# A graph layer on one core: ScalarE's transfers moved to SyncE's queue, stores in 256 KB pieces

## The chip, the cores and the metric

The kernel runs on one core of a Trainium2 chip. The metric is device time in microseconds (us) of one execution; lower is better. All numbers are in float32 unless a row says otherwise.

## The reference, cut to what matters

```python
h   = relu(layernorm(x))                          # x: 50000 x 128
m   = relu(concat(h[src], h[dst], edge_attr) @ Wm1 + bm1)   # 25000 edges, edge_attr: 32 wide
m   = relu(m @ Wm2 + bm2)
agg = segment_sum(m, dst, num_segments=50000)     # dst is sorted
u   = relu(concat(h, agg) @ Wu1 + bu1)
out = x + h + (u @ Wu2 + bu2)
```

## The kernel before, in words

Two parts follow each other, and each of the five engines has its program for both written out by hand, with semaphores between them. No planner orders anything: on each engine the order is that of the code.

**First part, 49 steps (STEPS).** Step s takes 512 edges (W) and 1024 nodes, that is two groups of 512 nodes. GpSimd gathers the rows of x at the edges' ends with 8 indirect DMAs of 128 rows (L368) into one of four buffers. VectorE makes the statistics of the step's ends (L454) and of the next step's nodes (L445), a chain of small instructions from `pair` (L466) to `shift` (L496), with the square root of it made by ScalarE (`root`, L591, read by the reciprocal L480); it adds x + h (L505) and the last bias b_out (L511), and normalises the ends (L519). ScalarE normalises the nodes (L596, eight per step), and moves what TensorE has summed out of PSUM: h of the ends (`relu_ends`, L603), h of the nodes (`relu_nodes`, L610), W_uh h + b_u1 (`w_h`, L615), the two layers of the message (m1t L619, m2t L623) and the messages (L634). TensorE transposes (ends L709, nodes L718) and multiplies (edges L731, ends L735 and L737, W_uh L725, the second layer L741, W_ua L756). All messages stay in SBUF.

Two results of the first part go to DRAM: W_uh h + b_u1 (`hu_scratch`) and x + h + b_out (`xh_scratch`), two groups each per step. ScalarE issues both, two steps late: in its step s it stores step s - 2, one transfer of 512 KB for each (L273, L278), in the middle of normalising the nodes, right ahead of m2t. At the beginning of its step s, right ahead of `root`, it also issues the load of the nodes of step s + 2 (L259, 512 KB) and of the edge attributes of step s + 1 (L268, 64 KB). ScalarE's program runs as a loop of four steps a turn (`run_steps`) for steps 4 to 43 and is written out for the rest. Both buffers that are stored (`ht`, `xh_o`) have two halves, one for even and one for odd steps; one semaphore per half (`s_sto`) counts both stores, and `relu_nodes` and x + h wait for it before they write a half again.

SyncE loads weights, indices and the first four steps' nodes and edges, then works on the early units: for the first groups of nodes, which have many edges, a part of the sum over edges is made within the first part by TensorE (L748) and added to `hu_scratch` by VectorE (L534). There are 11 such units of four steps; SyncE loads the group (L330) and stores it again (L332). Then it waits for the last gathers and loads the first four groups for the second part (L145, L148).

**Second part, 98 groups of 512 nodes.** One-hot matrices (L883, or ScalarE's L946 and L953) sum the messages per node on TensorE (L985, L986, high and low parts of the messages by L937 and L853); VectorE adds W_uh h (L906), ScalarE applies relu (L970), TensorE multiplies with W_out (L1019), VectorE adds x + h + b_out (L917), and SyncE loads and stores 256 KB per group for each of three tensors.

Of the kernel before, what the change touches and what calls it, by code (L numbers as in the profile page):

```python
# [18 lines left out]
STEPS = -(-E // W)  # L19
# [30 lines left out]
def at_least(s, k):  # L50

    return not isinstance(s, int) or s >= k


def below(s, k):

    return not isinstance(s, int) or s < k


def build(nc, x, ends, dst_rows, dst_cols, edge_t, wm1, bm1, wm2, bm2, wu1, bu1, wu2, bu2, out):  # L60
    with ExitStack() as ctx:
# [6 lines left out]
        def sem(name):  # L68
            return ctx.enter_context(nc.semaphore(name))
# [46 lines left out]
        s_hus, s_hu = sem("wh_summed"), sem("wh_ready")  # L116
        s_m1, s_m2, s_msg = sem("m1_summed"), sem("m2_summed"), sem("msg_summed")
        s_m1t, s_m2t, s_msgs = sem("m1t_ready"), sem("m2t_ready"), sem("msgs_ready")
        s_sto = [sem(f"scratch_stored{i}") for i in range(2)]

        s_early = sem("early_tiles_moved")
        s_emsg, s_ehot = sem("early_messages"), sem("early_onehots")
# [86 lines left out]
        with ExitStack() as one:  # L209
# [57 lines left out]
            def load_edges(eng, s, slot):  # L267
                eng.dma_start(edge[:, slot], edge_t[:, bass.ds(s * W, W)]).then_inc(s_ed[slot], 16)  # L268

            def store_hu(eng, s, half):  # L270
                eng.wait_ge(s_htn, 2 * (s + 1))
                eng.wait_ge(s_hu, 2 * (s + 1))
                eng.dma_start(hu_d[bass.ds(2 * s, 2)].rearrange("g p f -> p g f"), ht[:, half, 2:4]  # L273
                              ).then_inc(s_sto[half], 16)

            def store_xh(eng, s, half):
                eng.wait_ge(s_xh, 2 * (s + 1))
                eng.dma_start(xh_d[bass.ds(2 * s, 2)].rearrange("g p f -> p g f"), xh_o[:, half]  # L278
                              ).then_inc(s_sto[half], 16)

            def sync_1(sp):
                sp.dma_start(ends_all[:], ends).then_inc(s_idx, 16)
                sp.dma_start(rows_i[:], dst_rows).then_inc(s_ext, 16)

                load_nodes(sp, 0, 0)
                sp.dma_start(dst_i[:], dst_cols).then_inc(s_ext, 16)
                sp.dma_start(b_m1[:], bm1).then_inc(s_w, 16)
                sp.dma_start(b_m2[:], bm2).then_inc(s_w, 16)
                sp.dma_start(b_u1[:], bu1).then_inc(s_w, 16)

                sp.wait_ge(s_pre, 3)
                for a in range(2):
                    sp.dma_start(ext_d[a].rearrange("(q k) -> q k", k=2), ext[:, a, :]).then_inc(s_ext, 16)
                load_nodes(sp, 1, 1)
                load_edges(sp, 0, 0)
                sp.wait_ge(s_ext, 64)
                for a in range(2):
                    sp.dma_start(ext_all[:, a, :], ext_d[a].partition_broadcast(P)).then_inc(s_ext, 16)
                for to, of in ((w_src, wm1[0:D]), (w_dst, wm1[D:2 * D]), (w_edge, wm1[2 * D:2 * D + DE]), (w_msg, wm2),
                               (w_ua, wu1[D:2 * D])):  # L300
                    sp.dma_start(to[:], of).then_inc(s_w, 16)
                load_edges(sp, 1, 1)
                load_nodes(sp, 2, 2)
                load_edges(sp, 2, 2)
                load_nodes(sp, 3, 3)
                load_edges(sp, 3, 3)
                for to, of in ((w_uh, wu1[0:D]), (w_out, wu2), (b_out, bu2)):
                    sp.dma_start(to[:], of).then_inc(s_w, 16)

                sp.wait_ge(s_pre, TABLE)  # L310
                sp.dma_start(rng_d, rng_i[:]).then_inc(s_rng, 16)
                sp.wait_ge(s_rng, 16)
                sp.dma_start(ranges[:], rng_d.rearrange("(o g) c -> o (g c)", o=1)).then_inc(s_rng, 16)
                sp.dma_start(early_d, early_i[0:len(EARLY)]).then_inc(s_early, 16)
                sp.wait_ge(s_early, 16)
                at = 0
                for n, rows in itertools.groupby(range(len(EARLY)), lambda g: EARLY[g]):
                    rows = list(rows)
                    sp.dma_start(early[0:1, at:at + n * len(rows)].rearrange("o (g c) -> o g c", c=n),
                                 early_d[rows[0]:rows[-1] + 1, 0:n].rearrange("(o g) c -> o g c", o=1)  # L320
                                 ).then_inc(s_early, 16)
                    at += n * len(rows)


                for half in range(2):
                    sp.wait_ge(s_sto[half], 64)
                for unit, g in enumerate(GROUP_OF):
                    if unit:
                        sp.wait_ge(s_est, 16 * unit)
                    sp.dma_start(hu_e, hu_d[g]).then_inc(s_eld, 16)  # L330
                    sp.wait_ge(s_eadd, unit + 2)
                    sp.dma_start(hu_d[g], hu_e).then_inc(s_est, 16)  # L332


                for half in range(2):
                    sp.wait_ge(s_sto[half], 32)
                for t in range(8):

                    sp.wait_ge(s_last[t], 16)
                sp.wait_ge(s_esum, 1 + 4 * UNITS)  # L340
                sp.wait_ge(s_est, 16 * UNITS)
                for g in range(4):
                    load_hu(sp, g, g)
                    load_xh(sp, g, g)
                store_hu(sp, STEPS - 1, (STEPS - 1) % 2)
                store_xh(sp, STEPS - 1, (STEPS - 1) % 2)

            def gpsimd_1(pool, tiles):
                pool.iota(base_i[:], [[0, 1]], base=0, channel_multiplier=W).then_inc(s_cst, 1)
# [82 lines left out]
            def vector_1(dve, tiles):  # L432
# [103 lines left out]
                def body(s, slot, use):  # L536
# [11 lines left out]
                    def between(i):  # L548
                        if i < 8 and below(s, STEPS - 1):
                            stat_of_nodes(s + 1, after, i)  # L550
                        if i == 8 and at_least(s, 1):
                            dve.wait_ge(s_za, 2 * s)
                            if at_least(s, 3):
                                dve.wait_ge(s_sto[prev % 2], 64 * use + 32 * ((slot - 1) // 2))
                        if i in (8, 9) and at_least(s, 1):
                            x_plus_h(s - 1, prev, i - 8)
                        if i >= 10 and at_least(s, 1):
                            if not at_least(s, 2):
                                dve.wait_ge(s_w, 16 * 11)
                            add_b_out(s - 1, prev, i - 10)  # L560
# [23 lines left out]
            def scalar_1(act, tiles):  # L584
# [19 lines left out]

                def relu_nodes(s, slot, use):
                    if at_least(s, 2):
                        act.wait_ge(s_sto[slot % 2], 64 * use + 32 * (slot // 2))
                    for q in range(2):
                        act.wait_ge(s_trn, 2 * s + q + 1)
                        act.activation(ht[:, slot % 2, 2 + q, :], p_tr[2 + q][:], ACT.Relu).then_inc(s_htn, 1)  # L610
# [25 lines left out]

                def body(s, slot, use):
                    prev = (slot - 1) % 4
                    if at_least(s, 2) and below(s, STEPS - 2):
                        act.wait_ge(s_xs, 2 * (s - 1))  # L640
                        load_nodes(act, s + 2, (slot + 2) % 4)
                    if at_least(s, 3):
                        act.wait_ge(s_m1, s - 2)
                        load_edges(act, s + 1, (slot + 1) % 4)
                    root(s)
                    if at_least(s, 2):
                        w_h(s - 2, slot, 1)
# [4 lines left out]
                        early_message(s, slot, use)  # L652
                    normalise(s, slot, range(8, 12))
                    if at_least(s, 2):
                        store_hu(act, s - 2, slot % 2)
                        store_xh(act, s - 2, slot % 2)
                        m2t_of(s - 2)
                    normalise(s, slot, range(12, 16))
                    if at_least(s, 1):
# [5 lines left out]
                        tiles.begin()  # L665
                        act.wait_ge(s_early, 16 * (1 + len(set(EARLY))))

                run_steps(act, STEPS - 1, 4, STEPS - 3, 4, body)


                z = STEPS - 1
# [3 lines left out]
                m1t_of(z - 2)  # L675
                w_h(z - 1, prev, 0)
                normalise(z, slot, range(8, 12))
                store_hu(act, z - 2, prev2 % 2)
                store_xh(act, z - 2, prev2 % 2)
                m2t_of(z - 2)  # L680
                relu_ends(z - 1, prev)
                w_h(z - 1, prev, 1)
# [5 lines left out]
                m2t_of(z - 1, p_early)  # L688
                relu_ends(z, slot)
                msgs_of(z - 1)  # L690
                store_hu(act, z - 1, prev % 2)
                store_xh(act, z - 1, prev % 2)
                m1t_of(z)
                w_h(z, slot, 0)
                m2t_of(z, p_early)
# [116 lines left out]
        with ExitStack() as two:  # L812
# [7 lines left out]

            def sync_2(sp):
                for half in range(2):
                    sp.wait_ge(s_sto[half], 32 * ((STEPS + 1 - half) // 2))

                def store(g, slot):
                    sp.wait_ge(s_fin, g + 1)
# [49 lines left out]
            def vector_2(dve, tiles):  # L876
# [31 lines left out]
                def finish(g, slot, use):  # L908
                    dve.wait_ge(s_o, g + 1)
                    dve.wait_ge(s_ldx[slot], 16 * use + 16)  # L910
                    if at_least(g, 4):
                        dve.wait_ge(s_out[slot], 16 * use)
                    elif not at_least(g, 1):

                        for half in range(2):
                            dve.wait_ge(s_sto[half], 32 * ((STEPS + 1 - half) // 2))
                    dve.tensor_tensor(out_o[:, slot, :], p_out[slot][:], xh_i[:, slot, :], ALU.add).then_inc(s_fin, 1)  # L917

                def body(g, slot, use):
# [172 lines left out]
```

## Time and profile before

| | us |
|---|---|
| three runs: median (lowest to highest) | 791.87 (789.97 to 792.49) |
| span of the profiled execution, core 0 (the page gives no time around it) | 883.6 |
| TensorE matmul busy | 725.5 (82%) |
| VectorE busy | 678.5 (77%) |
| ScalarE busy | 627.6 (71%) |
| GpSimd busy | 534.3 (60%) |
| mean granted clock of TensorE | 0.982 |

Busy time is the time in which an engine's instructions ran; issuing a DMA, branches and registers don't count. The first part reaches to about 642 us of the span, the second takes the rest. Matmuls' ends are modelled, so a busy TensorE need not be at its peak. In the rows below PE is TensorE, PEld its weight loads, DVE VectorE, ACT ScalarE, POOL GpSimd and SP SyncE; a q behind the engine marks its sequencer, which issues DMAs. "remote" is a release that the trace attributes to no instruction, "issue" is time in which an engine waited for nothing that the trace shows.

### The profile page before, as it was taken

What the parts mean: (1) busy time and instruction counts of PE and PEld (TensorE: products, weight loads), DVE (VectorE), ACT (ScalarE), POOL (GpSimd) and SP (SyncE); (2) the same over time, 40 slices, a digit from 0 to 9 for tenths busy, and PEclk for the clock granted to TensorE, in tenths of its full rate; (3) what the DMA queues carried; (4) which work ended last, traced back from release to release, by engine and by line L of the source; (5) the groups of instructions that cost most, each with busy time, mean ns of one, the idle gap of its engine ahead of it and who ended that gap; (6) DMA issues with size and microseconds to landing.
All of it is one profiled execution on the core that took longest, in us unless ns stands there. A gap on an engine that the chain in (4) does not pass through costs nothing.

```text
span 883.6 us, 18308 instructions
## 1 busy us (share of the span) xinstructions
PE 725.5 (82%) x3154; PEld 426.7 (48%) x3155; DVE 678.5 (77%) x2304; ACT 627.6 (71%) x1434; POOL 534.3 (60%) x740
## 2 busy tenths in 40 slices
PE   0168878877888798888788888888999999999897
PEld 0034434433344443344443434444477878777765
DVE  3275877757768778777787777778779999898886
ACT  0247767756677777767777767768688889888885
POOL 7736666664756666666666666662067766665553
PEclk9999998998999999999999999999999999999999
DMA  6415655554555556565556555554567999999998
GB/s 153 104 60 183 202 177 201 193 168 153 169 187 182 198 193 217 169 190 193 188 192 217 192 170 190 186 197 151 198 212 214 293 330 344 348 351 347 351 348 305
DMA packets 102924, 190.34 MB, mean 215 GB/s; under 512 B 15481, under 2 KB 16892, under 8 KB 102896
## 3 DMA queue, kind: packets, MB, share of 16 engines
q1 hardware_dynamic: 49824, 87.46, 29.4%
q10 hardware_dynamic: 40528, 76.89, 24.1%
q0 software_dynamic: 12544, 25.72, 11.4%
q14 instruction: 22, 0.18, 0.1%
q8 instruction: 6, 0.10, 0.0%
HBM read 110.13 MB, written 79.87 MB: 215 GB/s over the span
## 4 chain that ended last, share of the span: by engine, by line
PE 24%; ACT 20%; issue 18%; DVE 15%; another core or an unknown queue 9%; ACTq 6%; DMA 4%; DVEq 2%; POOLq 1%; POOL 1%; SPq 0%
ACT zn L596 6%; PE bank L985 4%; PE bank L1019 4%; DVE xg L519 3%; PE bank L986 3%; PE bank L725 2%; PE bank L709 2%; DVE bn L454 2%; PE bank L756 2%; ACT m2t L623 2%; ACT ht L603 2%; PE bank L718 2%; DVE bn L445 2%; ACT dist L946 2%
## 5 line engine op out<-in xcount | busy, mean ns | idle before, releaser
L368 POOL DMA_INDIRECT xg<-x_in,hu_i x392 | 387.8, 989 | 213.7 <-remote 63.6
L853 POOL TENSOR_TENSOR low<-msgs,high 128x128 fp32r<-128x128 f32 x259 | 128.6, 509 | 107.7 <-ACT high L937 104.7
L596 ACT ACTIVATE zn<-xn,shift,rstd 128x128 f32<-128x128 f32 x392 | 160.2, 482 | 6.2 <-DVE rstd L492 4.6
L725 PE MATMUL bank<-ht,w_uh 128*128 128x512 f32 x196 | 112.0, 654 | 62.5 <-ACT ht L615 42.0
L985 PE MATMUL bank<-hot,low 128*128 128x512 f32 x259 | 116.8, 451 | 10.5 <-POOL low L853 3.8
L883 DVE TENSOR_SCALAR hot<-node,dst_f,minus_base 128x512 fp32r<-128x512 f32 x185 | 103.9, 598 | 11.4 <-issue 5.6
L1019 PEld LDWEIGHTS bank<-w_out,u_t 128*128 128x128 f32 x784 | 99.3, 191 | 13.8 <-issue 6.1
L519 DVE TENSOR_SCALAR xg<-xg,rstd,shift 128x128 f32<-128x128 f32 x392 | 105.7, 348 | 0.1
L1019 PE MATMUL bank<-w_out,u_t 128*128 128x128 f32 x784 | 105.0, 277 | 0.2 <-ACT u_t L970 0.2
L986 PE MATMUL bank<-hot,high 128*128 128x512 f32 x259 | 103.0, 398 | 0.0
L615 ACT ACTIVATE ht<-bank,b_u 128x512 f32<-128x512 f32 x98 | 67.2, 686 | 44.5 <-remote 23.1
L725 PEld LDWEIGHTS bank<-ht,w_uh 128*128 128x128 f32 x196 | 32.4, 198 | 133.3 <-issue 123.5
L445 DVE BATCH_NORM_STATS2 bn<-xn 128x6 f32<-128x128 f32 x392 | 94.2, 275 | 0.0
L603 ACT ACTIVATE ht<-bank 128x512 f32<-128x512 f32 x98 | 53.4, 591 | 51.4 <-remote 47.3
L709 PE MATMUL bank<-ident,xg 128*128 128x128 f32 x392 | 63.0, 293 | 26.5 <-issue 13.4
L480 DVE RECIPROCAL r<-sd 128x16 f32<-128x16 f32 (+1 forms) x50 | 12.5, 251 | 92.9 <-ACT sd L591 48.0
L454 DVE BATCH_NORM_STATS2 bn<-xg 128x6 f32<-128x128 f32 x392 | 81.0, 273 | 3.4 <-issue 3.2
L718 PE MATMUL bank<-ident,zn 128*128 128x128 f32 x392 | 53.0, 279 | 33.7 <-issue 33.7
L709 PEld LDWEIGHTS bank<-ident,xg 128*128 128x128 f32 x392 | 45.7, 147 | 71.5 <-issue 39.7
L937 ACT ACTIVATE high<-msgs 128x128 fp32r x259 | 70.2, 297 | 13.9 <-issue 12.3
L906 DVE TENSOR_TENSOR hu_i<-bank,hu_i 128x512 f32<-128x512 f32 x98 | 66.7, 681 | 14.2 <-PE bank L986 12.3
L718 PEld LDWEIGHTS bank<-ident,zn 128*128 128x128 f32 x392 | 47.1, 144 | 57.6 <-issue 56.7
(89 smaller groups left out, 1216.4 us busy)
## 6 DMA issues: line engine op xcount, KB each, us to landing
hu_i<-hu_scratch SPq DMA_DIRECT2D x98, 256.0 KB, 4.4
xh_i<-xh_scratch SPq DMA_DIRECT2D x98, 256.0 KB, 4.5
out<-xh_o SPq DMA_DIRECT2D x97, 256.0 KB, 4.4
hu_scratch<-ht ACTq DMA_DIRECT2D x48, 512.0 KB
xh_scratch<-xh_o ACTq DMA_DIRECT2D x48, 512.0 KB
xn<-x_in ACTq DMA_DIRECT2D x44, 512.0 KB
xg<-x_in,hu_i POOLq DMA_INDIRECT x392, 4.0
edge<-edge_t_in ACTq DMA_DIRECT2D x45, 64.0 KB
```

Source lines behind the costliest of these rows:

```text
L368: pool.indirect_dma_start(xg[:, slot, t, :], None, x, bass.IndirectOffsetOnAxis(ap=ends_all[:, s, t:t + 1], axis=0), engine_sem=s_made).th ...
L445: return dve.bn_stats(bn[:, slot % 2, 8 + t, :], xn[:, slot, t, :])
L519: ins = dve.tensor_scalar(xg[:, slot, t, :], xg[:, slot, t, :], rstd[:, half, t:t + 1], shift[:, half, t:t + 1], ALU.mult, ALU.add)
L596: ins = act.activation(zn[:, slot % 2, t - 8, :], xn[:, slot, t - 8, :], ACT.Relu, bias=shift[:, slot % 2, t:t + 1], scale=rstd[:, slot % ...
L709: ins = pe.transpose(p_tr[q][:, j * P:(j + 1) * P], xg[:, slot, 4 * q + j, :], ident[:])
L718: ins = pe.transpose(p_tr[2 + q][:, j * P:(j + 1) * P], zn[:, slot % 2, 4 * q + j, :], ident[:])
L725: pe.matmul(p_hu[:], w_uh[:], ht[:, slot % 2, 2 + n, :], start=True, stop=True).then_inc(s_hus, 1)
L853: return pool.tensor_tensor(low[:, at, :], msgs[:, k, :], high[:, at, :].bitcast(F32), ALU.subtract)
L883: return dve.tensor_scalar(hot[:, at, :], node[:], dst_f[:, bass.ds(k, 1)], minus_base[:, bass.ds(g, 1)], ALU.subtract, ALU.is_equal)
L985: pe.matmul(to, low[:, at, :], hot[:, at, :], start=start, stop=False, skip_group_check=True)
L986: return pe.matmul(to, high[:, at, :], hot[:, at, :], start=False, stop=stop, skip_group_check=True)
L1019: ins = pe.matmul(to[:, j * D:(j + 1) * D], u_t[:, slot % 2, j * P:(j + 1) * P], w_out[:], start=True, stop=True)
```

## The change

SyncE's program for the steps is written out, and takes ScalarE's transfers: in step s it loads the nodes of s + 2 and the edges of s + 1 behind the same waits as before, stores the early unit, stores W_uh h of step s - 2's second group and step s - 1's first, then x + h + b_out of step s - 1, and loads the next early unit. Each store is one group, 256 KB, and waits only for that group. The semaphore for both kinds of store becomes two (`s_sth`, `s_stx`), so `relu_nodes` waits for W_uh h's stores alone, and x + h for its own. ScalarE's loop now covers steps 4 to 47. The loads ahead of the second part stand behind the stores of step 47.

```diff
@@ stores
-            def store_hu(eng, s, half):
-                eng.wait_ge(s_htn, 2 * (s + 1))
-                eng.wait_ge(s_hu, 2 * (s + 1))
-                eng.dma_start(hu_d[bass.ds(2 * s, 2)].rearrange("g p f -> p g f"), ht[:, half, 2:4]
-                              ).then_inc(s_sto[half], 16)
-            def store_xh(eng, s, half):
-                eng.wait_ge(s_xh, 2 * (s + 1))
-                eng.dma_start(xh_d[bass.ds(2 * s, 2)].rearrange("g p f -> p g f"), xh_o[:, half]
-                              ).then_inc(s_sto[half], 16)
+            def store_hu(sp, s, n):
+                sp.wait_ge(s_hu, 2 * s + n + 1)
+                sp.dma_start(hu_d[2 * s + n], ht[:, s % 2, 2 + n, :]).then_inc(s_sth[s % 2], 16)
+            def store_xh(sp, s, n):
+                sp.wait_ge(s_xh, 2 * s + n + 1)
+                sp.dma_start(xh_d[2 * s + n], xh_o[:, s % 2, n, :]).then_inc(s_stx[s % 2], 16)
@@ sync_1
-                for half in range(2):
-                    sp.wait_ge(s_sto[half], 64)
-                for unit, g in enumerate(GROUP_OF):
+                def early_load(unit):
                     if unit:
                         sp.wait_ge(s_est, 16 * unit)
-                    sp.dma_start(hu_e, hu_d[g]).then_inc(s_eld, 16)
+                    else:
+                        for half in range(2):
+                            sp.wait_ge(s_sth[half], 64)
+                    sp.dma_start(hu_e, hu_d[GROUP_OF[unit]]).then_inc(s_eld, 16)
+                def early_store(unit):
                     sp.wait_ge(s_eadd, unit + 2)
-                    sp.dma_start(hu_d[g], hu_e).then_inc(s_est, 16)
-                for half in range(2):
-                    sp.wait_ge(s_sto[half], 32)
+                    sp.dma_start(hu_d[GROUP_OF[unit]], hu_e).then_inc(s_est, 16)
+                for s in range(1, STEPS):
+                    if 2 <= s < STEPS - 2:
+                        sp.wait_ge(s_xs, 2 * (s - 1))
+                        load_nodes(sp, s + 2, (s + 2) % 4)
+                    if 3 <= s < STEPS - 1:
+                        sp.wait_ge(s_m1, s - 2)
+                        load_edges(sp, s + 1, (s + 1) % 4)
+                    if s >= 8 and s % 4 == 0:
+                        early_store(s // 4 - 2)
+                    if s >= 2:
+                        store_hu(sp, s - 2, 1)
+                    store_hu(sp, s - 1, 0)
+                    for n in range(2):
+                        store_xh(sp, s - 1, n)
+                    if s >= 5 and s % 4 == 1 and s // 4 <= UNITS:
+                        early_load(s // 4 - 1)
+                z = STEPS - 1
+                store_hu(sp, z - 1, 1)
...
+                for half in range(2):
+                    sp.wait_ge(s_sth[half], 64)
+                    sp.wait_ge(s_stx[half], 64)
                 for g in range(4):
                     load_hu(sp, g, g)
                     load_xh(sp, g, g)
-                store_hu(sp, STEPS - 1, (STEPS - 1) % 2)
-                store_xh(sp, STEPS - 1, (STEPS - 1) % 2)
+                for n in range(2):
+                    store_xh(sp, z, n)
+                for n in range(2):
+                    store_hu(sp, z, n)
@@ scalar_1
                 def relu_nodes(s, slot, use):
                     if at_least(s, 2):
-                        act.wait_ge(s_sto[slot % 2], 64 * use + 32 * (slot // 2))
+                        act.wait_ge(s_sth[slot % 2], 64 * use + 32 * (slot // 2))
...
-                    if at_least(s, 2) and below(s, STEPS - 2):
-                        act.wait_ge(s_xs, 2 * (s - 1))
-                        load_nodes(act, s + 2, (slot + 2) % 4)
-                    if at_least(s, 3):
-                        act.wait_ge(s_m1, s - 2)
-                        load_edges(act, s + 1, (slot + 1) % 4)
                     root(s)
...
-                        store_hu(act, s - 2, slot % 2)
-                        store_xh(act, s - 2, slot % 2)
                         m2t_of(s - 2)
...
-                run_steps(act, STEPS - 1, 4, STEPS - 3, 4, body)
+                run_steps(act, STEPS - 1, 4, STEPS - 1, 4, body)
```

## Rows read from the trace of the kernel before

**Rows 1.** The waits of ScalarE: for whom, us in total, times, longest.

```profile
ACT ht L603 <- remote: 47.3, 26, 2.8
...
ACT ht L615 <- remote: 23.1, 13, 2.9
...
ACT m1t L619 <- remote: 10.2, 8, 2.2
```

**Rows 2.** ScalarE in order of time: start, us, line, operation, count [idle before].

```profile
608.13 0.31 ACT L591 ACTIVATE sd<-var,eps 128x16 f32<-128x16 f32 x1
...
611.94 0.48 ACTq L278 DMA_DIRECT2D xh_scratch<-xh_o  x1
...
613.48 0.67 ACT L623 ACTIVATE m2t<-bank,b_m 128x512 f32<-128x512 f32 x1
...
618.11 0.31 ACT L591 ACTIVATE sd<-var,eps 128x16 f32<-128x16 f32 x1
```

**Rows 3.** TensorE in order of time, four transposes of ends.

```profile
54.10 2.14 PE L709 MATMUL bank<-ident,xg 128*128 128x128 f32 x8 [1.68 <-DVE xg L519]
...
603.55 1.12 PE L709 MATMUL bank<-ident,xg 128*128 128x128 f32 x8
...
613.16 0.66 PE L709 MATMUL bank<-ident,xg 128*128 128x128 f32 x4
...
631.26 1.09 PE L709 MATMUL bank<-ident,xg 128*128 128x128 f32 x8
```

**Rows 4.** GpSimd: the page's group of gathers, busy and mean ns, idle before.

```profile
L368 POOL DMA_INDIRECT xg<-x_in,hu_i x392 | 387.8, 989 | 213.7 <-remote 63.6
```

**Rows 5.** GpSimd in order of time, three gathers.

```profile
3.61 1.13 POOL L368 DMA_INDIRECT xg<-x_in,hu_i  x1 [0.86 <-DMA hu_i<-ends_in]
...
5.05 0.95 POOL L368 DMA_INDIRECT xg<-x_in,hu_i  x1 [0.30 <-issue]
...
56.51 0.95 POOL L368 DMA_INDIRECT xg<-x_in,hu_i  x1 [12.02 <-PE bank L709]
```

**Rows 6.** Five engines in order of time, the tail of the first part.

```profile
621.82 0.48 ACTq L278 DMA_DIRECT2D xh_scratch<-xh_o  x1
...
622.71 0.67 SPq L148 DMA_DIRECT2D xh_i<-xh_scratch  x1
...
624.04 1.63 DVE L454 BATCH_NORM_STATS2 bn<-xg 128x6 f32<-128x128 f32 x8
...
624.99 0.69 ACT L615 ACTIVATE ht<-bank,b_u 128x512 f32<-128x512 f32 x1
...
629.18 1.10 PE L741 MATMUL bank<-m1t,w_msg 128*128 128x512 f32 x2
...
631.23 1.08 ACT L610 ACTIVATE ht<-bank 128x512 f32<-128x512 f32 x2 [2.19 <-DMA xh_scratch<-xh_o]
...
632.94 1.16 PE L756 MATMUL bank<-w_ua,m2t 128*128 128x128 f32 x8 [0.59 <-ACT m2t L623]
...
646.16 0.69 DVE L906 TENSOR_TENSOR hu_i<-bank,hu_i 128x512 f32<-128x512 f32 x1 [9.18 <-PE bank L986]
```

**Rows 7.** ScalarE and VectorE in order of time, one early step.

```profile
84.91 0.67 ACT L615 ACTIVATE ht<-bank,b_u 128x512 f32<-128x512 f32 x1
...
89.50 0.69 ACTq L273 DMA_DIRECT2D hu_scratch<-ht  x1
...
90.25 0.69 ACT L623 ACTIVATE m2t<-bank,b_m 128x512 f32<-128x512 f32 x1 [0.87 <-issue]
...
93.81 0.60 ACT L610 ACTIVATE ht<-bank 128x512 f32<-128x512 f32 x1
...
95.14 0.31 ACT L591 ACTIVATE sd<-var,eps 128x16 f32<-128x16 f32 x1 [0.25 <-issue]
...
95.48 0.25 DVE L480 RECIPROCAL r<-sd 128x16 f32<-128x16 f32 x1 [1.27 <-ACT sd L591]
```

**Rows 8.** The waits at both ends of the way from root to transposes.

```profile
ACT sd L591 <- issue: 15.9, 28, 1.2
...
PE bank L709 <- DVE xg L519: 13.0, 24, 1.7
```

**Rows 9.** The page's DMA issues: count, KB each, us to landing.

```profile
hu_i<-hu_scratch SPq DMA_DIRECT2D x98, 256.0 KB, 4.4
```

**Rows 10.** Busy time by stretch (PE, PEld, DVE, ACT, POOL), clock, DMA share, GB/s.

```profile
100.00:600.00 500.00, 413.85 (x1555) 205.59 (x1554) 377.04 (x1561) 354.17 (x776) 323.47 (x327) 0.98 0.57 188
...
650.00:883.00 233.00, 219.74 (x1274) 172.87 (x1272) 211.06 (x368) 194.37 (x484) 137.37 (x317) 1.00 0.94 321
```

More of the change, by code:

```diff
@@ L118, in build @@
         s_m1t, s_m2t, s_msgs = sem("m1t_ready"), sem("m2t_ready"), sem("msgs_ready")
-        s_sto = [sem(f"scratch_stored{i}") for i in range(2)]
+        s_sth = [sem(f"hu_stored{i}") for i in range(2)]
+        s_stx = [sem(f"xh_stored{i}") for i in range(2)]
         s_early = sem("early_tiles_moved")
@@ L553, in between @@
                             if at_least(s, 3):
-                                dve.wait_ge(s_sto[prev % 2], 64 * use + 32 * ((slot - 1) // 2))
+                                dve.wait_ge(s_stx[prev % 2], 64 * use + 32 * ((slot - 1) // 2))
                         if i in (8, 9) and at_least(s, 1):
@@ L677, in scalar_1 @@
                 normalise(z, slot, range(8, 12))
-                store_hu(act, z - 2, prev2 % 2)
-                store_xh(act, z - 2, prev2 % 2)
                 m2t_of(z - 2)
@@ L690, in scalar_1 @@
                 msgs_of(z - 1)
-                store_hu(act, z - 1, prev % 2)
-                store_xh(act, z - 1, prev % 2)
                 m1t_of(z)
@@ L822, in sync_2 @@
                 for half in range(2):
-                    sp.wait_ge(s_sto[half], 32 * ((STEPS + 1 - half) // 2))
+                    sp.wait_ge(s_sth[half], 32 * ((STEPS + 1 - half) // 2))
+                    sp.wait_ge(s_stx[half], 32 * ((STEPS + 1 - half) // 2))
                 def store(g, slot):
@@ L915, in finish @@
                         for half in range(2):
-                            dve.wait_ge(s_sto[half], 32 * ((STEPS + 1 - half) // 2))
+                            dve.wait_ge(s_stx[half], 32 * ((STEPS + 1 - half) // 2))
                     dve.tensor_tensor(out_o[:, slot, :], p_out[slot][:], xh_i[:, slot, :], ALU.add).then_inc(s_fin, 1)
```

## The prediction

> **What bounds the kernel now.** I read the slices first (the first 28 are the step loop, the last 11 the second part), then the waits by engine, then the timeline of single steps, and the chain of waits last. Except for the loads ahead of the second part, the whole change lies in the 49 steps of the first, so I look there.
>
> The profiled execution spans 883.57 us and the page tells no time around it; the runs' median is 791.87. So the profiled one is 91.7 us longer, and I first ask where. ScalarE's waits whose release the trace puts down to no instruction: the three largest rows sum to 47.3 + 23.1 + 10.2 = 80.6 us [rows 1]. All three are waits for TensorE's results; the timeline shows TensorE's own instructions running on meanwhile. After the last gather such waits are gone, and the steps take 618.11 - 608.13 = 9.98 us [rows 2]. TensorE's first transposes of step 0 stand at 54.10 and those of step 48 at 631.26 [rows 3]: 577.2 us for 48 steps, 12.02 each. If the 91.7 us lie in these steps alone, an unprofiled step takes (577.2 - 91.7) / 48 = 10.11 us. That agrees with the 9.98, so I take the steps after the last gather as the picture of the runs, and 791.87 as the base. Any time that a run has around its span would make the step still shorter.
>
> In that picture no engine has much room. TensorE goes from one step's transposes of ends to the next in 613.16 - 603.55 = 9.61 us without a stop [rows 3]. GpSimd needs 8 gathers per step at 0.989 us each [rows 4] and 0.30 us between two [rows 5], 10.31 us; it runs up to four buffers ahead and eats that lead up. Its own total is 3.61 (its first start) + 392 x 1.289 + 12.02 (the stop at 56.51) = 521.0 us; from VectorE's statistics of the last gathered step at 624.04 to the end are 259.5 us more [rows 4 to 6]. That floor is 780.5 us, so the change can gain 11.4 us at most, and each us around the span takes one off that.
>
> **The change part by part.**
>
> *Four issues leave ScalarE's queue in each step.* They take about 0.4 us each in its sequencer (0.69 for the one at 89.50, 0.48 at 611.94) [rows 2, 7]. They cost the engine nothing where its sequencer is ahead: at 611.94 the second store is issued while four normalisations run, and m2t follows them at 613.48 without a gap; the root at 618.11 has none either [rows 2]. They do cost where the sequencer is not ahead: m2t waits 0.87 us for an issue at 90.25 and the root 0.25 us at 95.14 [rows 7]. Over the profile, the root (L591, right behind the two loads) waits 15.9 us in 28 places [rows 8]; the first, 0.7 us at the start, has no transfer before it, so 15.2 us, or 0.31 us per step. That is all that SyncE can take off ScalarE.
>
> Is it on the path? VectorE's reciprocal waits for that root (1.27 us at 95.48) [rows 7], and from it follow scale and shift, the normalised ends, and TensorE's transposes. TensorE there waits 13.0 us in 24 places [rows 8]; this is the only place where an earlier root makes TensorE earlier, and TensorE is the engine that has no room. The price of the edit therefore lies between 0 (TensorE never waits there in a plain run, as in the long row of instructions after 603.55) and 24 x 0.31 = 7.4 us (each of the waits is shorter by the mean gap). The transposes of a step come in two halves, and one earlier root serves both, so I take half of it, **3.7 us**.
>
> *A rule on this.* The rows show issues lying mostly under running instructions [rows 2]. The Trainium skill, "DMA: Bandwidth & Descriptors", section "Issuing engines are not separate DMA queues", says that moving transfers to another engine saves only the sequencer's time to start them, usually small beside the transfer. By that rule the steps would give 0; it is the second case below.
>
> *The same issues on SyncE.* Written out, each step costs it four stores, one load of nodes, one of edges, and every fourth step one early load and one early store: 6.5 issues of 0.4 to 0.7 us each, as SyncE's own at 622.71 was at the longest [rows 6], 2.6 to 4.6 us of some 10. It has no arithmetic, so this hides. In order, it now waits: for x + h of step s-2 (before the nodes of s+2), for m1 of s-3, for the early unit's sum, for W_uh h of s-2 and of s-1, and for x + h + b of s-1. Behind each wait stand the next step's loads. The nodes of s+2 are issued once VectorE has added b for step s-2, in its step s-1; before, ScalarE issued them in its step s. VectorE reads them in its step s+1. So they come earlier, not later, and I cost that at 0. If SyncE were held up by a whole step, they would still have the lead that they have now.
>
> *Stores by group.* Number of bytes and row length (2 KB) stay; 98 transfers more. W_uh h of a step's first group leaves a step earlier, x + h likewise. The latest is W_uh h's second group, issued after ScalarE's first L615 of the step, 84.91 + 0.67, while ScalarE overwrites the buffer at 93.81 [rows 7]: 8.2 us. Landing of 256 KB takes 4.4 us at the median [rows 9]. Cost 0; the range of this is from 0 to the slower case below. ScalarE's old pair of 512 KB stores left a margin too: only one wait of 2.2 us falls on them, in the tail.
>
> *The tail.* Before, the eight loads for the second part went out up to 622.71, and ScalarE's last x + h store at 621.82 landed beside them only at about 631.2; L610 waited 2.19 us for it [rows 6]. Now that buffer's stores are gone by then and L610 can start at 629.04. TensorE then does m2 (L741, 629.18 + 1.10) and the last transposes (631.26 + about 0.95), so msg can start at 632.2 instead of 632.94 [rows 3, 6]: **0.7 us**, the rest is taken back by TensorE's order. The eight loads now wait for ScalarE's L615 at 624.99 + 0.69, so they go out at 625.7 to 629.5 and land by 634; VectorE wants the first sum at 646.16 [rows 6]. Cover of 12 us, cost 0. The two last x + h stores leave earlier and the end of the second part is unchanged: its DMA engines are busy 94% [rows 10] with the same bytes.
>
> Sum: 791.9 - 3.7 - 0.7 = **787.5 us**, on the median. In the profiled execution the same would be about 4 to 15 us off 883.6, as there are more of ScalarE's gaps in it.
>
> **The rivals.**
>
> *Nothing moves.* TensorE's 9.61 us and GpSimd's 10.31 us set the step, and ScalarE's freed time becomes waiting. For it: no gap at 618.11 [rows 2]. Against: the gaps at 90.25 and 95.14, in a step in which VectorE waited 1.27 us for ScalarE [rows 7]. Time: 791.9, or 791.2 with the tail.
>
> *The whole floor.* With ScalarE's sequencer free, jitter goes too and the steps run until GpSimd's gathers bound them: 780.5 us plus what lies around the span. For it: 15.2 us of gaps is more than enough. Against: TensorE has only 0.5 us per step to give, and only where it waits.
>
> *Slower: the second group's store lands too late.* Place: ScalarE's L610 (h of nodes into the buffer), which waits for W_uh h of step s-2; the store is now issued by SyncE behind the nodes, the edges and, in every fourth step, the early unit's store, all in one queue. It decides once landing takes more than 8.2 us. For it: the 9.4 us at 621.82, behind 2 MB of loads. Against: ahead of it stand at most 0.8 MB, and DMA is busy 57% in the steps [rows 10]. Price if it is as late as 9.4 us in the 11 steps with an early store: 11 x 1.2 = 13 us, 805 us; if only half as late, 798. The Trainium skill, same page, section "Measured (HBM→SBUF, 128 partitions, SWDGE, issued from GpSimd)", wants transfers of at least 1 MiB and so speaks for this rival, as halving adds fixed cost per transfer. The 4.4 us of the 256 KB loads are this case's number.
>
> **How the numbers follow.** Forecast (small gain) 0.45, nothing moves 0.32, whole floor 0.09, slower 0.14. A difference under 0.3% (2.4 us) is about what cannot be told from no change. The forecast's own range is 784 to 790.5; some 0.06 of it lies within 0.3%. Faster: 0.39 + 0.09 = 0.48. Same: 0.32 + 0.06 = 0.38. Slower: 0.14. The range goes from 780 (the floor) to 796 (a third of the slower case), leaving out about 0.15.
>
> **What would show it.** In the profile after: no transfer in ScalarE's queue; "issue" before L591 near 1 us in all instead of 15.9; the reciprocal's wait in total shorter by about as much; TensorE's wait for the normalised ends below 13.0 us; L610 with no wait for a DMA in the tail; about 6 issues per step on SyncE. If ScalarE's gaps are gone and TensorE's step is still 9.6 to 10.1 us, the second case holds. If L610 waits for a store, or VectorE for nodes, it is the slower one. I am wrong in the base if TensorE's late releases shrink or grow with the change: then they are not the profile's alone.

## The result, and the profile after

The changed kernel takes 772.27 us at the median (770.19 to 774.11), the kernel before 791.3 in the same series: ratio 0.9754, 95% interval 0.9733 to 0.9775. That is 19.0 us less, against 4.4 forecast; it lies below my range, and 8.2 us below the 780.5 us that I had called the floor.

The profiled execution of after took 774.11 us with a span of 772.4, so 1.7 us lie around a span. On its page, the span and the two groups that answer to [rows 3, 4]:

```profile
span 772.4 us, 18091 instructions
...
L391 POOL DMA_INDIRECT xg<-x_in,hu_i x392 | 388.6, 991 | 120.0 <-DMA xg<-x_in,hu_i 104.6
...
L720 PE MATMUL bank<-ident,xg 128*128 128x128 f32 x392 | 63.3, 286 | 20.8 <-DVE xg L542 20.6
```

GpSimd's idle time ahead of the gathers was 213.7 us in [rows 4], with "remote" as its largest part; it is now 120.0, of which 104.6 are the 0.30 us between one gather and the next. ScalarE's "remote" waits of [rows 1] have no counterpart in after. That alone shows nothing about the change: I had said that those waits belong to the profile of before alone. So I took a second profile of the unchanged kernel first, and from here on compare with that one.

> The kernel before, unchanged, for a second profiled execution. Theory P (the 91.7 us that the first profile was longer than its runs belong to that one execution): the span comes out within 5 us of 790, the 'remote' waits of ScalarE and the 12.02 us stop of GpSimd at the start are gone, and the waits that are left show where some 19 us lie against the changed kernel. Theory Q (this program is slowed by every profile): a span of 860 to 890 with the same 'remote' waits.

That execution took 791.93 us, span 790.2. Theory P stands: none of the "remote" waits is there, and the first profile (883.57) was a disturbed execution of the same program. First the line of ScalarE's square root in both kernels: count, ns of one (least, median, most), first and last start; below it what ended its idle time, and who waited for it (us, times). Before, second profile:

```profile
L591 ACT ACTIVATE sd<-var,eps x50: 299/308/318, 26.7 to 536.0; 128x16 f32<-128x16 f32 x48, 128x8 f32<-128x8 f32 x2
...
  issue: 20.1, 34
...
  DVE r L480: 58.5, 50
```

The same view of after:

```profile
L614 ACT ACTIVATE sd<-var,eps x50: 298/308/321, 26.3 to 517.6; 128x16 f32<-128x16 f32 x48, 128x8 f32<-128x8 f32 x2
...
  issue: 0.3, 1
...
  DVE r L503: 32.3, 38
```

There is one root per step, and one more at the start. From the first to the last are 509.3 us before and 491.3 after: 18.0 us, and the spans differ by 17.8. All of the gain lies between these two rows, in the steps; startup and second part give nothing. The 20.1 us of "issue" ahead of the root are gone, and VectorE's reciprocal waits 26.2 us less.

Before (second profile) in order of time, start and duration in us, [idle before]: the first transposes of ends, the front of one step, the last gather, and the last statistics and transposes of ends:

```profile
37.80 2.24 PE L709 MATMUL bank<-ident,xg 128*128 128x128 f32 x8 [1.76 <-DVE xg L519]
...
263.81 1.08 ACT L610 ACTIVATE ht<-bank 128x512 f32<-128x512 f32 x2
...
264.42 0.40 ACTq L259 DMA_DIRECT2D xn<-x_in  x1
264.99 0.35 ACTq L268 DMA_DIRECT2D edge<-edge_t_in  x1
265.46 0.31 ACT L591 ACTIVATE sd<-var,eps 128x16 f32<-128x16 f32 x1 [0.57 <-issue]
...
265.80 0.25 DVE L480 RECIPROCAL r<-sd 128x16 f32<-128x16 f32 x1 [1.26 <-ACT sd L591]
...
512.82 0.94 POOL L368 DMA_INDIRECT xg<-x_in,hu_i  x1 [0.30 <-DMA xg<-x_in,hu_i]
...
532.52 1.63 DVE L454 BATCH_NORM_STATS2 bn<-xg 128x6 f32<-128x128 f32 x8
...
539.66 1.10 PE L709 MATMUL bank<-ident,xg 128*128 128x128 f32 x8
```

The same places in the timeline of after:

```profile
37.51 2.24 PE L720 MATMUL bank<-ident,xg 128*128 128x128 f32 x8 [0.70 <-DVE xg L542]
...
212.65 1.07 ACT L633 ACTIVATE ht<-bank 128x512 f32<-128x512 f32 x2
213.60 0.31 ACT L614 ACTIVATE sd<-var,eps 128x16 f32<-128x16 f32 x1
...
213.95 0.25 DVE L503 RECIPROCAL r<-sd 128x16 f32<-128x16 f32 x1 [0.73 <-ACT sd L614]
...
217.94 0.94 SPq L277 DMA_DIRECT2D xh_scratch<-xh_o  x2
218.93 0.43 SPq L260 DMA_DIRECT2D xn<-x_in  x1
...
510.69 0.97 POOL L391 DMA_INDIRECT xg<-x_in,hu_i  x1 [0.30 <-DMA xg<-x_in,hu_i]
...
514.10 1.63 DVE L477 BATCH_NORM_STATS2 bn<-xg 128x6 f32<-128x128 f32 x8
...
521.32 1.09 PE L720 MATMUL bank<-ident,xg 128*128 128x128 f32 x8
```

Read the rows from 263.81 on in before, and from 212.65 on in after. In before the sequencer of ScalarE issues the load of the nodes while the engine still rectifies (L610 runs to 264.89), but the load of the edges comes out behind it, up to 265.34, and the root starts 0.57 us after the engine fell idle. In after the root follows the rectifier at once.

The other rows tell the rest. The first transposes of ends stand at 37.80 and 37.51, where the first profile had 54.10 [rows 3]. The gathers end at 513.76 before and 511.66 after, the same time to 2 us. But before takes its last statistics of ends at 532.52, 18.8 us after the last gather, and after at 514.10, 2.4 us after it. From there to the end of the span are 257.7 and 258.3 us. So before was late on its steps with the gathers waiting for it in the buffers; after runs close behind its gathers.

### The profile page after: what moved, and what is told of

The parts are those of the page before. It is cut to its first block, busy times and chain, and to the rows that moved or that the text cites. A ratio compares the mean times of both kernels' runs of the same rounds, so it can differ in the third digit from the quotient of the medians.

```text
span 772.4 us, 18091 instructions
## 1 busy us (share of the span) xinstructions
PE 701.1 (91%) x3154; PEld 420.8 (54%) x3155; DVE 674.9 (87%) x2304; ACT 619.1 (80%) x1434; POOL 537.0 (70%) x740
## 4 chain that ended last, share of the span: by engine, by line
PE 32%; DVE 18%; ACT 17%; issue 16%; DMA 9%; DVEq 3%; ACTq 2%; POOLq 1%; POOL 1%; SPq 0%
ACT zn L619 7%; DVE xg L542 6%; DMA xg<-x_in,hu_i 5%; PE bank L997 4%; PE bank L767 3%; PE bank L1031 3%; PE bank L998 3%; PE bank L742 3%; PE bank L746 3%; PE bank L729 3%; PE bank L759 3%; PE bank L720 3%; PE bank L736 2%; PE bank L748 2%; ACT ht L633 2%
## 5 line engine op out<-in xcount | busy, mean ns | idle before, releaser
L391 POOL DMA_INDIRECT xg<-x_in,hu_i x392 | 388.6, 991 | 120.0 <-DMA xg<-x_in,hu_i 104.6
L736 PE MATMUL bank<-ht,w_uh 128*128 128x512 f32 x196 | 105.1, 618 | 2.7 <-ACT ht L638 2.6
L642 ACT ACTIVATE m1t<-bank,b_m 128x512 f32<-128x512 f32 x49 | 33.7, 687 | 64.8 <-PE bank L748 64.8
L720 PE MATMUL bank<-ident,xg 128*128 128x128 f32 x392 | 63.3, 286 | 20.8 <-DVE xg L542 20.6
L720 PEld LDWEIGHTS bank<-ident,xg 128*128 128x128 f32 x392 | 43.5, 142 | 65.0 <-DVE xg L542 62.1
L638 ACT ACTIVATE ht<-bank,b_u 128x512 f32<-128x512 f32 x98 | 67.3, 687 | 10.1 <-PE bank L736 10.1
L997 PEld LDWEIGHTS bank<-hot,low 128*128 128x128 f32 x259 | 48.8, 188 | 44.3 <-issue 22.0
L929 DVE TENSOR_TENSOR xh_o<-bank,xh_i 128x512 f32<-128x512 f32 x98 | 66.7, 681 | 2.6 <-PE bank L1031 0.8
```

What stands on the lines that cost most here:

```text
L391: pool.indirect_dma_start(xg[:, slot, t, :], None, x, bass.IndirectOffsetOnAxis(ap=ends_all[:, s, t:t + 1], axis=0), engine_sem=s_made).th ...
L720: ins = pe.transpose(p_tr[q][:, j * P:(j + 1) * P], xg[:, slot, 4 * q + j, :], ident[:])
L736: pe.matmul(p_hu[:], w_uh[:], ht[:, slot % 2, 2 + n, :], start=True, stop=True).then_inc(s_hus, 1)
L997: pe.matmul(to, low[:, at, :], hot[:, at, :], start=start, stop=False, skip_group_check=True)
```

## The experiments

Theory A: each issue costs ScalarE time, wherever it stands. Theory B: the earlier and smaller stores give the gain. Theory C, formed after the first four kernels: only what stands ahead of the square root costs.

**Only the engine changed, stores as before.** The changed kernel's SyncE program, with the old stores in it:

```diff
-                    if s >= 2:
-                        store_hu(sp, s - 2, 1)
-                    store_hu(sp, s - 1, 0)
-                    for n in range(2):
-                        store_xh(sp, s - 1, n)
+                    if s >= 2:
+                        store_hu(sp, s - 2, s % 2)
+                        store_xh(sp, s - 2, s % 2)
```

> SyncE, written out, issues every transfer, but the stores stay as before: 512 KB each, one semaphore a half, both of step s - 2 in step s. Theory A (the gain is the time that the issues took of ScalarE): 770 to 776 us, the whole gain. Theory B (the gain is that W_uh h is stored earlier and in halves, so that ScalarE's rectifiers don't wait for the landing): 786 to 792 us. If both have a part, between them.

776.85 us, ratio 0.9813 (0.9785 to 0.9841): 14.7 of the 19.0 us. Ahead of the root "issue" is 0.3 us in all, as in after. The 4.6 us to the changed kernel stay open; what is known of them stands further down.

**Only the stores changed, ScalarE issues all.**

```diff
-                        store_hu(act, s - 2, slot % 2)
-                        store_xh(act, s - 2, slot % 2)
+                        store_hu(act, s - 2, slot % 2, 1)
+                    if at_least(s, 1):
+                        store_hu(act, s - 1, prev % 2, 0)
+                    if at_least(s, 2):
+                        for n in range(2):
+                            store_xh(act, s - 2, slot % 2, n)
```

> ScalarE issues every transfer as before, but the stores are the changed kernel's: 256 KB each, W_uh h and x + h on semaphores of their own, the first group of W_uh h a step earlier. It has two issues a step more on ScalarE. Theory A: no gain, 790 to 815 us, since 96 issues more stand in ScalarE's program. Theory B: 772 to 780 us.

792.41 us, ratio 1.0007 (0.9989 to 1.0025): no gain, so theory B falls as the cause. Theory A does not fare much better: 96 issues more on ScalarE, and no loss either. "Issue" ahead of the root is 19.6 us, as in before.

**Only the loads moved to SyncE.**

```diff
-                        load_nodes(act, s + 2, (slot + 2) % 4)
...
-                        load_edges(act, s + 1, (slot + 1) % 4)
+                for s in range(1, STEPS):
+                    if 2 <= s < STEPS - 2:
+                        sp.wait_ge(s_xs, 2 * (s - 1))
+                        load_nodes(sp, s + 2, (s + 2) % 4)
...
```

SyncE's work on the early units stands in the same loop here; ScalarE's stores are untouched.

> Only the two loads of a step go to SyncE; both stores stay on ScalarE as before. Theory A: about half of the gain, 779 to 785 us, as half of the issues leave ScalarE. Theory B: no gain, 788 to 792 us.

818.67 us, ratio 1.036 (1.0311 to 1.0408): slower by 27 us, which neither theory expected. Its largest wait of ScalarE, from the view of waits (us, times, longest):

```profile
ACT ht L625 <- DMA xh_scratch<-xh_o: 88.3, 43, 3.2
```

L625 is the rectifier that overwrites the buffer of W_uh h. One step of it in order of time:

```profile
275.69 0.37 SPq L259 DMA_DIRECT2D xn<-x_in  x1
...
276.06 0.41 ACTq L273 DMA_DIRECT2D hu_scratch<-ht  x1
...
276.56 0.43 ACTq L278 DMA_DIRECT2D xh_scratch<-xh_o  x1
...
283.48 1.08 ACT L625 ACTIVATE ht<-bank 128x512 f32<-128x512 f32 x2 [2.04 <-DMA xh_scratch<-xh_o]
```

SyncE issues the load as soon as VectorE has summed x + h, and that is when ScalarE issues its two stores: 1.5 MB are issued within 0.9 us. Both stores share one semaphore, so the rectifier waits for x + h too, 6.9 us after its issue. In before the load left at 264.42, some 4 us ahead of that step's stores, and the rectifier found its store landed. Two more runs took this apart.

**Loads on SyncE, and the new stores on ScalarE** (the edits of the last two together).

> The loads go to SyncE as in the run that came out at 818.67 us, but ScalarE's stores are now 256 KB each, with the first group of W_uh h a step earlier and W_uh h on a semaphore of its own. Theory D (that run was slower because the load, the store of W_uh h and that of x + h went out together, and ScalarE's rectifiers waited for the landing of both stores): 772 to 785 us, with no wait for a transfer ahead of the rectifiers. Its rival (SyncE's loads slow the step in some other way, for instance by a second hardware queue against the gathers): 805 to 820 us again.

783.25 us, ratio 0.9897 (0.9849 to 0.9946), and no wait for a transfer ahead of the rectifiers: theory D stands. Some 35 us lie between the two kernels, which differ in the stores alone. So the stores by group are worth nothing while the loads are ScalarE's, and some 35 us once SyncE issues the loads and ScalarE the stores. They differ from the old ones in three things at once: the size, the earlier first group, and a semaphore of their own for W_uh h; which of them it is was not tried. What this kernel lacks to 772 may be a wait of m2t for "issue", 16.5 us in 37 places, behind the four stores; no run shows that it costs this much.

The old stores need not collide either. In the run at 776.85, where SyncE issues everything, the load leaves behind them, and no rectifier of nodes waits for a transfer:

```profile
256.53 0.38 SPq L273 DMA_DIRECT2D hu_scratch<-ht  x1
256.95 0.47 SPq L278 DMA_DIRECT2D xh_scratch<-xh_o  x1
258.08 0.38 SPq L259 DMA_DIRECT2D xn<-x_in  x1
```

**The loads behind the root, all on ScalarE.** The kernel before, with one move:

```diff
-                    if at_least(s, 2) and below(s, STEPS - 2):
-                        act.wait_ge(s_xs, 2 * (s - 1))
-                        load_nodes(act, s + 2, (slot + 2) % 4)
-                    if at_least(s, 3):
-                        act.wait_ge(s_m1, s - 2)
-                        load_edges(act, s + 1, (slot + 1) % 4)
                     root(s)
                     if at_least(s, 2):
                         w_h(s - 2, slot, 1)
+                    if at_least(s, 2) and below(s, STEPS - 2):
+                        act.wait_ge(s_xs, 2 * (s - 1))
+                        load_nodes(act, s + 2, (slot + 2) % 4)
+                    if at_least(s, 3):
+                        act.wait_ge(s_m1, s - 2)
+                        load_edges(act, s + 1, (slot + 1) % 4)
+                    if at_least(s, 2):
                         m1t_of(s - 2)
```

> The kernel before with one move inside ScalarE's program: the two loads are issued behind the square root and one bias of W_uh h instead of ahead of them, where ScalarE next waits for TensorE anyway (0.76 us a step in the second profile of before). ScalarE still issues every transfer. Theory C (only the issues that stand ahead of the square root cost time, 0.55 us a step, because VectorE waits for the root): 772 to 779 us, most of the gain without SyncE. Theory A (each issue costs ScalarE time wherever it stands): 788 to 793 us.

772.59 us, ratio 0.9769 (0.9724 to 0.9815): the whole gain, without SyncE and with the old stores. This run decides for theory C. The front of one of its steps, in order of time:

```profile
250.71 0.40 ACTq L259 DMA_DIRECT2D xn<-x_in  x1
250.73 0.60 ACT L610 ACTIVATE ht<-bank 128x512 f32<-128x512 f32 x1
251.21 0.32 ACT L591 ACTIVATE sd<-var,eps 128x16 f32<-128x16 f32 x1
251.28 0.36 ACTq L268 DMA_DIRECT2D edge<-edge_t_in  x1
251.40 0.70 ACT L615 ACTIVATE ht<-bank,b_u 128x512 f32<-128x512 f32 x1
251.56 0.25 DVE L480 RECIPROCAL r<-sd 128x16 f32<-128x16 f32 x1 [0.86 <-ACT sd L591]
```

The sequencer runs ahead of its engine: it issues both loads, up to 251.64, while the engine works on the rectifier, the root and the bias, and behind them ScalarE waits for TensorE anyway.

**One load behind the root.** As above, but the load of the edges stays ahead.

> The kernel before with only the load of the nodes moved behind the square root and the bias of W_uh h; the load of the edges stays ahead of the root. It gives the size of one issue. Theory C1 (what counts is how long the issues hold the sequencer, here 0.75 us for the two and 0.35 for one): half of the gain, 779 to 784 us. Theory C2 (one issue still fits under the rectifier that runs at that time, only the second one comes out behind it): nearly the whole gain, 772 to 777 us.

773.22 us, ratio 0.9779 (0.9762 to 0.9795): theory C2. The front of a step of this kernel, in order of time:

```profile
252.53 1.07 ACT L610 ACTIVATE ht<-bank 128x512 f32<-128x512 f32 x2
253.07 0.36 ACTq L268 DMA_DIRECT2D edge<-edge_t_in  x1
253.55 0.31 ACT L591 ACTIVATE sd<-var,eps 128x16 f32<-128x16 f32 x1
```

The one issue ends at 253.43, under the rectifier that runs to 253.60, and the root follows at once. In before it is the second one that sticks out. In these runs an issue has no price by the piece; what counts is whether it ends before the engine needs the next instruction.

**Two needless issues put back into the changed kernel**, ahead of the root, or where the stores had been:

```diff
+                def extra(s):
+                    for n in range(2):
+                        act.dma_start(extra_d[bass.ds(2 * s + n, 1)].rearrange("g p f -> p (g f)"), w_uh[:, 0:16]
+                                      ).then_inc(s_extra, 16)
...
+                    extra(s)
                     root(s)
```

> The changed kernel, with two transfers a step more that nobody needs: 8 KB each, issued by ScalarE ahead of the square root. Theory C: they stand where before's loads stood, so the step becomes 0.5 to 0.6 us longer again and the time returns to 786 to 794 us. Rival (what counts is the bytes or the landing of the transfers, not the issue): 771 to 776 us.

787.14 us, ratio 0.9958 (0.9938 to 0.9979); on this chip before had 790.17 and the kernel with the loads behind the root 772.59, so two small issues ahead of the root give back 14.6 us of it. They wait for nothing, so it is the issuing that costs, and not the waits for x + h and m1 that stood ahead of before's loads. The view of its root's line, idle time ahead of it that ended with an issue:

```profile
  issue: 18.0, 37
```

> The changed kernel with the same two extra transfers a step, issued by ScalarE where before's stores stood, between the first and the second four normalisations. Theory C: they cost next to nothing there, 772 to 777 us. Theory A: as dear as ahead of the root, 786 to 794 us.

773.3 us, ratio 0.9777 (0.9729 to 0.9825): in the stores' place they are free to within about a microsecond. The same instructions with the same bytes differ by 13.8 us by their place alone, so theory A falls, and so does an explanation by bytes. What makes up the other 3.0 us to before is open.

**Is after at its floor?** Three gathers under way become six (`AHEAD = 6`):

> The changed kernel with six gathers under way on GpSimd in place of three. Theory E (the changed kernel ends at the chain of gathers, and 0.3 us of each gather's 1.3 is the wait for the third one before it): the gathers end well before 500 us, the steps of 10.0 us are then all that is left, and the time falls by 1 to 6 us, to 766 to 771. Rival (the wait is the pace at which gathers can be written anyway): the last gather still ends at 510 to 516 us and the time stays at 771 to 774 us.

771.71 us, ratio 0.9738 (0.9714 to 0.9762), the same as after, the last gather ends at 510.8, and 0.30 us still lie between two gathers: the rival is right, this is their pace. Then both kernels without one gather of eight:

```diff
-                    for t in range(8):
-                        n = 8 * s + t
+                    for t in range(8 if s == STEPS - 1 else 7):
+                        n = 7 * s + t
```

> The changed kernel without the gather of the eighth tile of each step but the last (that tile stays zero), so 344 gathers of 392. Theory E: the last gather ends near 450 us if nothing holds it, the steps set the end, at 25 + 49 x 10.0 us for the last one's root, and the time is 765 to 771 us: the gathers are only just the bound, with steps close behind. Rival (gathers alone bind): it falls by a good part of 48 x 1.3 = 62 us.

765.72 us, ratio 0.966 (0.9625 to 0.9694), 6.0 us under the run with six gathers on the same chip. Now it is GpSimd that waits, for free buffers; from the view of waits of this kernel:

```profile
POOL xg L395 <- DMA xg<-x_in,hu_i: 90.4, 295, 0.5
...
POOL xg L395 <- PE bank L726: 53.3, 42, 1.6
```

> The kernel before, with the same gathers left out. Theory C and E together (before is bound by its steps of 10.5 us and its gathers are done 20 us before they are needed): no change, 786 to 792 us. Rival (before was bound by the gathers as well): it falls as the changed kernel does.

787.3 us, ratio 0.993 (0.9906 to 0.9953). Before loses 5.3 us as well, so "no change" was not quite right, and the medians alone, 6.0 and 5.3 us, hardly tell the two kernels apart. The profiled runs, one of each kernel, show where the time goes. After's last statistics of ends are done at 510.96 instead of 515.73, 4.8 us earlier, and the stretch behind them is 4.0 us shorter; before's are done at 532.32 instead of 534.15, 1.8 us earlier, and 2.0 us shorter behind. What shortens the second part I cannot say: the eighth tiles hold zeros there, but its instructions are the same. Against the run with six gathers, whose statistics are done at 514.09, the 4.8 us are 3.1. In the first part, then, 48 gathers fewer, some 60 us of GpSimd's time, bring before 1.8 us and after 3 to 5.

VectorE's waits say it more clearly. Its statistics of the ends wait for a gather nowhere in before (second profile), 8.6 us in 7 places in after, and in the run with both loads behind the root as follows (us, times, longest):

```profile
DVE bn L454 <- DMA xg<-x_in,hu_i: 19.4, 18, 1.7
```

So without the issues ahead of the root the first part ends at its gathers, and its steps stand right behind that bound.

## Why the prediction was wrong

**The base.** I put all of the 91.7 us into the 48 steps. The second profile starts its transposes at 37.80 where the first had 54.10: 16.3 us lay in the startup. With that, by the same division, a step is (577.2 - 75.4) / 48 = 10.45 us and not 10.11; the second profile has (539.66 - 37.80) / 48 = 10.46. After has (521.32 - 37.51) / 48 = 10.08. I had the step of after, and took it for that of before.

**The picture of the runs.** This step failed first. I took the two roots after the last gather, 9.98 us apart and with no gap ahead of the root at 618.11 [rows 2], as undisturbed ones. They stand in the written-out end of ScalarE's program, ahead of its very last root at 627.57. No nodes are left to load there: ahead of the root at 608.13 stands a single issue, of edges, under the rectifier, and ahead of the one at 618.11 none. These are steps without the very cost that I was to price. That 9.98 lay near my 10.11 looked like two sources that agree; one was wrong, and the other was another kind of step.

**The size of the issues.** I named the right row: the root behind the two loads, "issue" [rows 8]. This is the term of the sum that was mis-sized, and with it the path: 3.7 us forecast, 18.0 measured between the roots. The row had 15.2 us, 0.31 per step; the clean profile has 20.1 us in 34 places, 0.59 each. In the disturbed profile late results of TensorE probably hid part of it. Then I let it count only at the 24 places where TensorE waits, 13.0 us in all [rows 8], and took half. In the clean profile TensorE waits there in 89 places: 36.2 us before, and 20.6 after. The view of waits over the whole span, before (second profile):

```profile
PE bank L709 <- DVE xg L519: 36.2, 89, 1.8
```

And three rows of the same view of after:

```profile
ACT m1t L642 <- PE bank L748: 64.8, 48, 3.9
...
PE bank L720 <- DVE xg L542: 20.6, 57, 1.1
...
DVE bn L477 <- DMA xg<-x_in,hu_i: 8.6, 7, 3.9
```

The way from the root over VectorE to the transposes was the path in nearly every step, and the gap came through nearly whole: 19.8 us of gap gone, 18.0 of time. ScalarE's freed time became a wait for TensorE ahead of m1t: 41.4 us before, 64.8 after. TensorE's 9.61 us [rows 3] was its step with no wait, not its step in the loop.

**The floor.** 780.5 held the 12.02 us stop of GpSimd [rows 5], which the second profile has not. Without it, it is 768.5, and after's spans of 768.4 to 772.4 lie up to 4 us above it. "The whole floor" was the rival that happened, with its mechanism borne out (the steps run until the gathers bound them: 8.6 us of waiting for gathers in the row above). Its time, 780.5 us and the 1.7 around a span, was 10 us too high; I gave it 0.09.

**Stores, SyncE and the tail.** SyncE's issues did hide, and no transfer is left in ScalarE's queue. "They come earlier, not later, and I cost that at 0" missed that earlier can collide: the run at 818.67 is that collision. It is absent at 783.25, with the stores by group, and at 776.85, with the old stores and every transfer on SyncE. The slower rival, a late store, did not come about here, but it had the right place. The tail's 0.7 us did not show: the stretch from the last statistics to the end is 257.7 us before and 258.3 after.

**The signs.** The gap ahead of the root (0.3 us), the reciprocal (26.2 us less, where I had expected some 15) and L610's tail came. Two misled: TensorE's wait for the normalised ends is above 13.0 us and not below, and "TensorE's step still 9.6 to 10.1 us" with the gaps gone is what I had put down to no change. Both compare with the disturbed profile. The last sign, "wrong in the base", also came, but it read wrongly: TensorE's late releases are gone in after, and in the second profile of before as well, so they were that profile's alone. The base was wrong in where the 91.7 us lay.

**The rule.** The two issues hold ScalarE's sequencer 0.75 us in the step shown, beside 6.3 us until the nodes have landed (median of the page of after). The Trainium skill, "DMA: Bandwidth & Descriptors", section "Issuing engines are not separate DMA queues", says that another engine saves the sequencer's time alone, usually small beside the transfer. The runs agree, on what is saved and on small beside the transfer. But small beside the transfer is not small for the kernel: 18.0 us are 2.3% of it, and my "the steps would give 0" did not follow from the rule.

**What stays open.** The engine alone gave 776.85 and the whole change 772.27, in two series. In the former ScalarE has 6.7 us of "issue" in 10 places between 100 and 500 us, one in every fourth step, ahead of its copy of an early message, where it loads registers; after has none there. In its profile the last statistics of ends are done at 519.02, 3.3 us later than in after's. What makes it late wasn't tried. Nor is it known what disturbed the first profile.

## What to carry to other kernels

Before pricing anything from a profile that is far from the runs' own times, take a second one; no correction by subtraction stood up here. Price an issue of a transfer by its place: here it was free while the engine still worked or was going to wait, and it cost what stuck out ahead of the instruction on which another engine waited, so moving a line within the program can do what moving it to another engine does. When a load is moved earlier, look for the stores that it now meets.

## What I had not expected of the hardware

Two profiled executions of one program spanned 883.57 and 790.2 us; the first had waits of 80.6 us on releases that the trace put down to no instruction [rows 1], the second none. Moving two loads to another engine, with ScalarE's stores as they were, made the kernel 27 us slower, and two needless transfers of 8 KB per step cost some 14 us at one place of a queue and about 1 us or less at another.
